# Graph stage: TensorE transposes h_whole in place of a contiguous copy, and two engines' loops are written out

## The chip, the cores and the metric

The kernel runs on one core of one Trainium2 chip. The metric is the time of one execution on the device in microseconds (us), the median of three runs.

## What is computed

The input x has 32 batches of 256 nodes with 128 features. A graph network (L0) with an LSTM over windows of 1 to 4 nodes gives h. Then come a residual sum with a layer norm, an edge attention over 256 edges (L1), and a second residual sum with a layer norm. Cut to what matters:

```
h = relu(adj @ (relu(adj @ (x @ Wg0 + bg0)) @ Wg1 + bg1))
for p in 1..4:  h[:, p-1::p] = last hidden state of an LSTM over windows of p nodes of h
x1 = layernorm(x + h)
Xq, Xv = x1 @ W_lin.T, x1 @ W_val.T
e = sum(leaky_relu(Xq[src] + Xq[dst]) * a) + log(adj[src, dst] + eps)
attn = softmax of e over the edges with one src
out = layernorm(x1 + segment_sum(attn * Xv[dst], src) @ W_out.T)
```

The batches are handled in 16 pairs (NK = 16). The heads are 4 of 32 features.

## The kernel before

The program has one instruction stream for each engine, written by hand, and the streams meet only at semaphores: `ge(engine, semaphore, n)` makes an engine wait until the count is n. No scheduler reorders anything. There are four stages one after the other.

1. The first stage (the two graph layers), pair by pair.
2. The LSTM, 33 steps in a fixed order (`STEPS`). Its last steps write `h_whole`, a tile of 128 partitions (features) by 256 nodes by 32 batches of fp32. Within a partition the 32 batches of one node lie side by side, so two nodes of one batch are 32 elements, or 128 bytes, apart. Six node slices are written by GpSimd (L452), the last two jobs by VectorE (L792, `last_states`). The very last job is written in two halves by batch; `last_h` counts 1 for the job before and then 1 for each half.
3. The graph stage, which is where the change is. It is a software pipeline over the 16 pairs. Each engine has a function `graph(i, par)` that does, in iteration i, the steps of different pairs: the rows of pair i, the x1 of pair i-1, and so on down to pair i-7.
4. The rows stage: the attention applied, the output product, the second layer norm, and the stores.

For pair j, the graph stage does the following. I call t(j), y(j), std(j), gather(j) the step of pair j.

- ScalarE copies the pair out of `h_whole` into `h_pair`, which has its 512 elements (2 batches by 256 nodes) side by side (L574, `pair_of`).
- TensorE transposes `h_pair` in four blocks of 128 x 128 into one PSUM bank `ps_t` (L1134, `rows_of`): this is t(j). A transpose loads its block as the weights of the array (a LDWEIGHTS record, PEld) and streams the identity past it. There is one `ps_t`, so t(j) waits for y(j-1).
- VectorE adds x to it (`y`, L904), takes the statistics (`stat` L918, `mv` L935); ScalarE takes the root (`std`, L618); VectorE makes `rstd` (L908) and `x1` (L927).
- ScalarE and GpSimd split x1 into a high and a low part (`x1_hi` L607, `x1_lo` L458); TensorE multiplies them by the `gather` matrix (eight matmuls of 512 columns, gather(j)); ScalarE copies the result (`dst_x` L614, `both_hi` L615), VectorE makes `both_lo` (L940), TensorE the query product `ps_q` and the values `ps_v`, ScalarE `qs` (L598) and `values` (L600), VectorE `lr` (L913), TensorE the head sums (`head_raw`). TensorE's matmuls other than the transposes all have line L1003, that of a helper; they are told apart by their tiles.

In one iteration TensorE issues: gather(i-3), t(i+1), the head sums of pair i-7, and the query and value products of pair i-5. ScalarE issues: `qs` and `values` of pair i-6, `x1_hi` of pair i-2, the copy of pair i+2, `dst_x` and `both_hi` of pair i-4, `std` of pair i. The helper `stages(...)` writes the first and the last iterations out and the middle ones as a hardware loop of two iterations a pass: on ScalarE iterations 8 to 13, on TensorE iterations 10 to 13. Inside the loop, addresses and wait counts come from a register.

Of the kernel before, what the change touches and what calls it, by code (L numbers as in the profile page):

```python
# [19 lines left out]
P = 128  # L20
# [48 lines left out]
def build(nc, x, adjT, adj, layers, WihT, WhhT, bih, bhh, linear, heads, src, ends, out):  # L69
    NK = x.shape[0]  # L70
    B = 2 * NK
    JT = x.shape[3]
    T = JT * P
    D = x.shape[4]
    SK = WihT.shape[1]
# [12 lines left out]
    JW = {1: [32] * 8, 2: [32] * 4, 3: [32, 32, 21], 4: [32, 32]}  # L88
# [5 lines left out]
    def sb(stack, name, shape, dt=F32):  # L94
        return stacks[stack].enter_context(nc.sbuf_tensor(name, shape, dt))
# [11 lines left out]
    ident = sb("all", "ident", [P, P])  # L107
# [68 lines left out]
    h_whole = sb("whole", "h_whole", [P, T, B])  # L176
# [11 lines left out]
    rstd = [sb("edges", f"rstd{i}", [P, 2 * JT]) for i in range(2)]  # L188
    shift = [sb("edges", f"shift{i}", [P, 2 * JT]) for i in range(2)]

    h_pair = [sb("graph", f"h_pair{i}", [P, 2, T]) for i in range(2)]
    y = [sb("graph", f"y{i}", [P, 2 * JT, D]) for i in range(2)]
    x1_hi = [sb("graph", f"x1_hi{i}", [P, 2 * JT, D], F32R) for i in range(2)]
    x1_lo = [sb("graph", f"x1_lo{i}", [P, 2 * JT, D], F32R) for i in range(2)]
# [28 lines left out]
    ps_t = ps[:, 4, :]  # L223
# [10 lines left out]
    def sem(name):  # L234
        return stacks["all"].enter_context(nc.semaphore(name))
# [16 lines left out]
    in_gate, keep_gate, c_ready, tanh_ready = (sem(s) for s in ("in_gate", "keep_gate", "c_ready", "tanh_ready"))  # L252
    h_ready, h_high, h_split, last_h = sem("h_ready"), sem("h_high"), sem("h_split"), sem("last_h")
    sum_ready, last_half = sem("sum_ready"), sem("last_half")
    hp_ready, t_ps, y_ready, stats_ready, mv_ready = (sem(s) for s in ("hp_ready", "t_ps", "y_ready", "stats_ready", "mv_ready"))
    std_ready, rstd_ready, x1_ready, x1_high, x1_split = (sem(s) for s in ("std_ready", "rstd_ready", "x1_ready", "x1_high", "x1_split"))
    gv_ps, both_high, dst_ready, both_split = (sem(s) for s in ("gv_ps", "both_high", "dst_ready", "both_split"))
    q_ps, q_ready, lr_ready = sem("q_ps"), sem("q_ready"), sem("lr_ready")
# [7 lines left out]
    def ge(eng, s, value):  # L266

        if isinstance(value, int) and value <= 0:
            return
        eng.wait_ge(s, value)  # L270
# [5 lines left out]
    def stages(eng, n, last, head, body, ahead=0):  # L276

        for i in range(head):
            body(i, i % 2)
        stop = n - ahead - (n - ahead - head) % 2  # L280
        with eng.Fori(head, stop - 1, 2) as i:
            body(i, head % 2)
            body(i + 1, (head + 1) % 2)
        for i in range(stop, n + last):
            body(i, i % 2)

    def valid(j, n=NK):
        return not isinstance(j, int) or 0 <= j < n
# [48 lines left out]
    SUMS = len(JW[SK]) * (SK - 1)  # L337
# [57 lines left out]
    def _(pool):  # L395
# [12 lines left out]
        def first(i, par):  # L408
# [5 lines left out]
            if valid(i - 4):  # L414
# [5 lines left out]
                nc.gpsimd.tensor_tensor(wlo[:, c], raw[:, c], whi[:, c].bitcast(F32), ALU.subtract).then_inc(wl_split, 1)  # L420

        stages(pool, NK, 4, 6, first)


# [29 lines left out]
        def graph(i, par):  # L454
            if valid(i - 2):
# [3 lines left out]
                                        x1_hi[par][:, :, :].bitcast(F32), ALU.subtract).then_inc(x1_split, 1)  # L459

        stages(pool, NK, 2, 4, graph)

        attn_k = attn[:, :, :, :].rearrange("p (k b) j h -> p k (b j h)", b=2)
# [27 lines left out]
    def _(act):  # L491
# [13 lines left out]
        def first(i, par):  # L505
# [18 lines left out]
            if valid(i - 4):  # L524
                act.wait_ge(h2_ps, i - 3)
                nc.scalar.activation(hT_hi[:, :, bass.ds((i - 4) * 2, 2)].rearrange("f t b -> f b t"),
                                     ps_h2[par].rearrange("f (b t) -> f b t", b=2), ACT.Relu).then_inc(h2_high, 1)

        stages(act, NK, 4, 6, first)

        def tanh_cell(m):
# [13 lines left out]
        for n, st in enumerate(STEPS):  # L545
            p, s, nw, par = st["p"], st["s"], st["nw"], n % 2
# [21 lines left out]
            if not starts_at(n + 1):  # L568
                tanh_cell(n)

        def pair_of(j, par):

            ge(act, t_ps, j - 1)
            nc.scalar.copy(h_pair[par][:, :, :], h_whole[:, :, bass.ds(j * 2, 2)].rearrange("f t b -> f b t")  # L574
                           ).then_inc(hp_ready, 1)


        act.wait_ge(sum_ready, SUMS)
        act.wait_ge(last_h, len(JW[SK]))
        pair_of(0, 0)  # L580
        pair_of(1, 1)

        act.wait_ge(last_h, len(JW[SK]) + 1)


# [3 lines left out]
        def exponentials(h):  # L589
            act.wait_ge(soft_dve, SOFT_SHIFTED[h])  # L590
            nc.scalar.activation(ex[:, :], top[:, :], ACT.Exp).then_inc(soft_act, 1)

        def graph(i, par):
            if valid(i - 6):
                act.wait_ge(q_ps, i - 5)

                ge(act, lr_ready, i - 7)
                nc.scalar.copy(qs[par][:, :, :].rearrange("p b e -> p (b e)"), ps_q).then_inc(q_ready, 1)  # L598
                act.wait_ge(v_ps, i - 5)
                nc.scalar.copy(values[:, bass.ds(i - 6, 1)].rearrange("p k g d -> p (k g d)"), ps_v).then_inc(v_ready, 1)  # L600
            if isinstance(i, int) and i == SHIFT_AT + 1:
                exponentials(0)
            if valid(i - 2):

                act.wait_ge(x1_ready, i - 1)
                ge(act, gv_ps, i - 3)
                nc.scalar.copy(x1_hi[par][:, :, :], x1[:, bass.ds(i - 2, 1)].rearrange("p k g d -> p (k g) d")).then_inc(x1_high, 1)  # L607
            if valid(i + 2):
                pair_of(i + 2, par)
            if valid(i - 4):  # L610

                act.wait_ge(gv_ps, i - 3)
                ge(act, v_ps, i - 5)
                nc.scalar.copy(dst_x[par][:, :, :], ps_gv[par][:, :, E:2 * E]).then_inc(dst_ready, 1)  # L614
                nc.scalar.copy(both_hi[par][:, :, :], ps_gv[par][:, :, 0:E]).then_inc(both_high, 1)  # L615
            if valid(i):
                act.wait_ge(mv_ready, i + 1)
                nc.scalar.activation(std[par][:, :], mv[par][:, :, 1], ACT.Sqrt, bias=eps_ln[:, :]).then_inc(std_ready, 1)  # L618

        stages(act, NK, 6, 8, graph, ahead=2)  # L620

        exponentials(1)

# [377 lines left out]
    def _(pe):  # L1001
        def mm(out_, lhsT, rhs, start, stop):
            return nc.tensor.matmul(out_, lhsT, rhs, start=start, stop=stop, skip_group_check=True)  # L1003
# [5 lines left out]
        for n, (part, j) in enumerate(terms):  # L1009
            last = mm(ps_h2[0][:, 0:T], ones[:, :], part[:, j, :], n == 0, n == len(terms) - 1)  # L1010
# [115 lines left out]

        def rows_of(j, par):

            pe.wait_ge(hp_ready, j + 1)
            ge(pe, y_ready, j)  # L1130
            for b in range(2):
                for t in range(JT):
                    c = (b * JT + t) * P
                    last = nc.tensor.transpose(ps_t[:, c:c + P], h_pair[par][:, b, t * P:(t + 1) * P], ident[:, :])  # L1134
            last.then_inc(t_ps, 1)

        def graph(i, par):
# [13 lines left out]
            if valid(i + 1):  # L1151
                rows_of(i + 1, 1 - par)
# [46 lines left out]

        for g in range(4):  # L1200
            pe.wait_ge(gate_sb[g], STEPS[-1]["full"] + 1 if g == GATE_F else NS)
        rows_of(0, 0)
        stages(pe, NK, 7, 10, graph, ahead=1)

        turn_scores(1)

# [73 lines left out]
```

## Time and profile before

| | us |
|---|---|
| median of 3 runs (509.64 to 511.19) | 509.7 |
| the profiled execution | 510.39 |
| its span, first to last instruction | 508.5 |
| TensorE matmul busy (PE) | 461.4 (91%) |
| TensorE weight loads busy (PEld) | 388.1 (76%) |
| VectorE busy (DVE) | 374.4 (74%) |
| ScalarE busy (ACT) | 311.2 (61%) |
| GpSimd busy (POOL) | 98.2 (19%) |

The profiled execution is 0.69 us above the median, and 1.9 us of it lie outside the span. The graph stage runs from about 357 to 446 us of the span. "Busy" of PE is a modelled figure, since matmuls are pipelined: whether TensorE is full is read from when the next instruction starts, not from how long one lasts. In a timeline row the bracket gives the idle time ahead of the group and what ended it.

### The profile page before, as it was taken

How to read it: one execution, taken by the hardware profiler on the slowest of the kernel's cores; microseconds unless marked ns; L12 is line 12 of the kernel's file. 1: busy time of each engine (PE TensorE's matmuls, PEld its weight loads, DVE VectorE, ACT ScalarE, POOL GpSimd, SP SyncE). 2: the span in 40 equal slices, each digit the busy share in tenths (PEclk: the TensorE clock that was granted, in tenths of full speed). 3: DMA queues.
4: the chain of work that ended last, by engine and by line, in shares of the span. 5: the costliest groups of instructions: out<-in, count | busy, mean ns of one | idle time of the engine just before them, and what ended most of it. 6: DMA issues, size and time to landing. Idle time of an engine off the chain costs nothing. (4 is left out here: it accounts for less than half of the span.)

```text
span 508.5 us, 7465 instructions
## 1 busy us (share of the span) xinstructions
PE 461.4 (91%) x2418; PEld 388.1 (76%) x2418; DVE 374.4 (74%) x767; ACT 311.2 (61%) x446; POOL 98.2 (19%) x105
## 2 busy tenths in 40 slices
PE   5999996989979899999999999998379999988992
PEld 5999895767857677778798878876268888977992
DVE  2777776399584867867667776546799999688886
ACT  4767655477646475464646445554768786624897
POOL 3454565000000000000000113201132232123330
PEclk9999999798999999999999999999579999989996
DMA  6612210000000000000000000000112120000223
GB/s 191 213 54 62 55 49 1 1 0 0 1 0 0 1 1 1 0 2 0 0 1 0 2 1 1 0 1 1 62 63 59 46 62 0 2 2 0 97 95 139
DMA packets 8522, 16.09 MB, mean 32 GB/s; under 512 B 1456, under 2 KB 1840, under 8 KB 8240
## 3 DMA queue, kind: packets, MB, share of 16 engines
q1 hardware_dynamic: 8496, 15.75, 9.6%
q8 instruction: 15, 0.25, 0.2%
q14 instruction: 11, 0.09, 0.1%
HBM read 11.56 MB, written 4.19 MB: 31 GB/s over the span
## 5 line engine op out<-in xcount | busy, mean ns | idle before, releaser
L563 ACT ACTIVATE gate<-ps,bias_gate 128x1024 f32<-128x1024 f32 (+1 forms) x115 | 119.4, 1085 | 79.6 <-PE ps L1003 78.9
L1003 PE MATMUL ps<-hT_hi,wl_hi 128*128 128x512 f32 (+1 forms) x230 | 75.1, 409 | 11.0 <-ACT gate L563 6.7
L1003 PE MATMUL ps<-hT_hi,wl_lo 128*128 128x512 f32 (+1 forms) x230 | 73.6, 402 | 0.0
L1003 PE MATMUL ps<-hT_lo,wl_hi 128*128 128x512 f32 (+1 forms) x230 | 69.9, 404 | 0.0
L452 POOL TENSOR_TENSOR h_whole<-hT_hi,hT_lo 128x1024 f32<-128x1024 f32 x6 | 15.0, 2501 | 254.0 <-PE ps L1003 254.0
L1003 PEld LDWEIGHTS ps<-hT_hi,wl_hi 128*128 128x128 f32 x230 | 43.1, 194 | 25.4 <-ACT gate L563 10.9
L808 DVE TENSOR_TENSOR gate<-gate,tanh_c 128x1024 f32<-128x1024 f32 (+1 forms) x31 | 37.2, 1200 | 31.2 <-ACT tanh_c L542 31.0
L1003 PEld LDWEIGHTS ps<-hT_lo,wl_hi 128*128 128x128 f32 x230 | 44.0, 193 | 11.1
L1003 PEld LDWEIGHTS ps<-hT_hi,wl_lo 128*128 128x128 f32 x230 | 44.0, 193 | 11.0
L775 DVE TENSOR_TENSOR gate<-gate 128x1024 f32<-128x1024 f32 (+1 forms) x16 | 19.5, 1216 | 42.3 <-ACT gate L563 42.3
L542 ACT ACTIVATE tanh_c<-cell 128x1024 f32<-128x1024 f32 (+1 forms) x24 | 24.4, 1018 | 29.4 <-DVE cell L773 15.2
L1003 PE MATMUL ps<-h_rec_hi,wl_hi 128*128 128x512 f32 (+1 forms) x128 | 38.6, 382 | 0.1
L1003 PE MATMUL ps<-h_rec_hi,wl_lo 128*128 128x512 f32 (+1 forms) x128 | 38.4, 381 | 0.0
L1003 PE MATMUL ps<-h_rec_lo,wl_hi 128*128 128x512 f32 (+1 forms) x128 | 35.7, 380 | 0.0
L458 POOL TENSOR_TENSOR x_lo<-x,x_hi 128x512 fp32r<-128x512 f32 x16 | 20.8, 1300 | 63.2 <-ACT x_hi L607 63.2
L1003 PE MATMUL ps<-scatter,vs 128*128 128x256 f32 x128 | 31.7, 396 | 0.0
L927 DVE TENSOR_SCALAR x<-y,mv,rstd 128x128 f32<-128x128 f32 (+1 forms) x64 | 29.1, 515 | 0.0
L1003 PEld LDWEIGHTS ps<-h_rec_hi,wl_hi 128*128 128x128 f32 x128 | 23.7, 188 | 5.3 <-DVE h_rec_hi L811 0.6
L412 POOL TENSOR_TENSOR x_lo<-xs,x_hi 128x512 fp32r<-128x512 f32 x16 | 20.7, 1292 | 35.2 <-ACT x_hi L503 35.2
L1003 PEld LDWEIGHTS ps<-h_rec_hi,wl_lo 128*128 128x128 f32 x128 | 23.8, 188 | 4.6
L1003 PEld LDWEIGHTS ps<-h_rec_lo,wl_hi 128*128 128x128 f32 x128 | 23.7, 188 | 4.5
L1003 PEld LDWEIGHTS ps<-scatter,vs 128*128 128x128 f32 x128 | 24.4, 200 | 3.1
(161 smaller groups left out, 968.4 us busy)
## 6 DMA issues: line engine op xcount, KB each, us to landing
xs<-in_x SPq DMA_DIRECT2D x32, 256.0 KB, 2.6
out<-res SPq DMA_DIRECT2D x14, 256.0 KB, 2.0
wl_raw<-in_WihT SPq DMA_DIRECT2D x1, 1024.0 KB, 5.0
wl_raw<-in_WhhT SPq DMA_DIRECT2D x1, 1024.0 KB, 4.9
out<-res_last SPq DMA_DIRECT2D x2, 256.0 KB, 2.0
adjT_raw<-in_adjT SPq DMA_DIRECT2D x1, 256.0 KB, 2.7
adj_raw<-in_adj SPq DMA_DIRECT2D x1, 256.0 KB, 2.9
layers_raw<-in_layers SPq DMA_DIRECT2D x1, 192.5 KB, 4.0
```

The costliest lines, as they stand in the source:

```text
L412: nc.gpsimd.tensor_tensor(x_lo[par][:, :, :, :], xs[par][:, :, :, :], x_hi[par][:, :, :, :].bitcast(F32), ALU.subtract).then_inc(x_split, 1)
L452: nc.gpsimd.tensor_tensor(whole, hi.bitcast(F32), lo.bitcast(F32), ALU.add).then_inc(sum_ready, 1)
L458: nc.gpsimd.tensor_tensor(x1_lo[par][:, :, :], x1[:, bass.ds(i - 2, 1)].rearrange("p k g d -> p (k g) d"), x1_hi[par][:, :, :].bitcast(F32 ...
L542: nc.scalar.activation(flat(tanh_c[par], st["nw"]), flat(cell_of(st, par), st["nw"]), ACT.Tanh).then_inc(tanh_ready, 1)
L563: nc.scalar.activation(flat(gate[g][par], nw), ps[:, 2 * g:2 * g + 2, 0:nw * HB], GATE_FUNC[g], bias=bias_gate[:, p - 1, r:r + 1]).then_in ...
L775: nc.vector.tensor_tensor(gg, gi, gg, ALU.mult).then_inc(in_gate, 1)
L808: nc.vector.tensor_tensor(go, go, th, ALU.mult).then_inc(h_ready, 1)
L927: last = nc.vector.tensor_scalar(dst_rows[:, g, :], y[1 - par][:, g, :], mv[1 - par][:, g, 0:1], rstd[1 - par][:, g:g + 1], ALU.subtract, ...
L1003: return nc.tensor.matmul(out_, lhsT, rhs, start=start, stop=stop, skip_group_check=True)
```

## The change

`h_pair`, its copies and its semaphore go. TensorE's transposes read their blocks straight out of `h_whole`, so each weight load takes 128 elements that lie 128 bytes apart. Ahead of the first one TensorE now waits for all of `h_whole`. On ScalarE and TensorE the graph stage's loop is written out in full (`straight`); VectorE and GpSimd keep their loops.

```diff
-    h_pair = [sb("graph", f"h_pair{i}", [P, 2, T]) for i in range(2)]
...
+    def straight(n, last, body):
+
+        for i in range(n + last):
+            body(i, i % 2)
...
-        def pair_of(j, par):
-
-            ge(act, t_ps, j - 1)
-            nc.scalar.copy(h_pair[par][:, :, :], h_whole[:, :, bass.ds(j * 2, 2)].rearrange("f t b -> f b t")
-                           ).then_inc(hp_ready, 1)
-
-
-        act.wait_ge(sum_ready, SUMS)
-        act.wait_ge(last_h, len(JW[SK]))
-        pair_of(0, 0)
-        pair_of(1, 1)
-
         act.wait_ge(last_h, len(JW[SK]) + 1)
...
-            if valid(i + 2):
-                pair_of(i + 2, par)
...
-        stages(act, NK, 6, 8, graph, ahead=2)
+        straight(NK, 6, graph)
...
         def rows_of(j, par):
 
-            pe.wait_ge(hp_ready, j + 1)
             ge(pe, y_ready, j)
...
-                    last = nc.tensor.transpose(ps_t[:, c:c + P], h_pair[par][:, b, t * P:(t + 1) * P], ident[:, :])
+                    last = nc.tensor.transpose(ps_t[:, c:c + P], h_whole[:, t * P:(t + 1) * P, bass.ds(j * 2 + b, 1)].rearrange("f t b -> f (t b)"), ident[:, :])
...
+        pe.wait_ge(sum_ready, SUMS)
+        pe.wait_ge(last_h, len(JW[SK]) + 1)
         rows_of(0, 0)
-        stages(pe, NK, 7, 10, graph, ahead=1)
+        straight(NK, 7, graph)
```

ScalarE's queue where the LSTM ends and the graph stage begins, before (a table load is put in by the compiler ahead of a function that needs another table; Ln for `log_adj`, Sqrt for `std`):

```order
L574 COPY h_pair<-h_whole 128x512 [waits last_h,sum_ready]
L574 COPY h_pair<-h_whole 128x512
L587 ACT_TABLE_LOAD [waits graph_dve]
L587 ACTIVATE log_adj<-adj_edge 128x2 [waits last_h]
L574 COPY h_pair<-h_whole 128x512 [waits t_ps]
L618 ACT_TABLE_LOAD
L618 ACTIVATE std<-mv,eps_ln 128x4 [waits mv_ready]
L574 COPY h_pair<-h_whole 128x512 [waits t_ps]
```

and now:

```order
L579 ACT_TABLE_LOAD [waits graph_dve]
L579 ACTIVATE log_adj<-adj_edge 128x2 [waits last_h]
L608 ACT_TABLE_LOAD
L608 ACTIVATE std<-mv,eps_ln 128x4 [waits mv_ready] x2
L599 CAST x_hi<-x 128x512 [waits x1_ready]
L608 ACTIVATE std<-mv,eps_ln 128x4 [waits mv_ready]
```

Between the last `tanh_c` and the first `std` three copies have gone, and the two table loads follow each other with only `log_adj` between them.

TensorE's queue at the same place, before:

```order
L1134 MATMUL ps<-ident,h_pair 128x128 [waits gate_sb3,gate_sb2,hp_ready,gate_sb1,gate_sb0]
L1134 MATMUL ps<-ident,h_pair 128x128 x3
L1134 MATMUL ps<-ident,h_pair 128x128 [waits y_ready,hp_ready]
L1134 MATMUL ps<-ident,h_pair 128x128 x3
L1134 MATMUL ps<-ident,h_pair 128x128 [waits y_ready,hp_ready]
```

and now:

```order
L1123 MATMUL ps<-ident,h_whole 128x128 [waits gate_sb3,sum_ready,gate_sb2,last_h,gate_sb1,gate_sb0]
L1123 MATMUL ps<-ident,h_whole 128x128 x3
L1123 MATMUL ps<-ident,h_whole 128x128 [waits y_ready]
L1123 MATMUL ps<-ident,h_whole 128x128 x3
L1123 MATMUL ps<-ident,h_whole 128x128 [waits y_ready]
```

The transposes stand where they stood, and each group waits for one semaphore less; the first now waits for `last_h` and `sum_ready` itself.

## Rows read from the trace of the kernel before

**Rows 1.** the graph stage by stretches: engine busy us (records), granted clock, DMA share, GB/s
```profile
core 0: us, PE busy (x) PEld busy (x) DVE busy (x) ACT busy (x) POOL busy (x), PEclk, DMA share, GB/s
357.00:362.00 5.00, 2.17 (x8) 1.43 (x8) 3.10 (x12) 4.69 (x6) 0.00 (x0) 0.52 0.06 5
...
387.00:425.00 38.00, 38.00 (x245) 33.72 (x246) 38.00 (x128) 30.04 (x55) 10.43 (x8) 1.00 0.18 49
```

**Rows 2.** timeline of TensorE, steady stretch: start us, us, engine, line, operation
```profile
391.69 0.71 PE L1003 MATMUL ps<-gather,x_hi 128*128 128x512 f32 x2
...
393.63 0.60 PE L1134 MATMUL ps<-ident,h_pair 128*128 128x128 f32 x4
394.07 0.95 PE L1003 MATMUL ps<-head_raw,lr 128*128 128x4 f32 x8
...
396.47 0.71 PE L1003 MATMUL ps<-gather,x_hi 128*128 128x512 f32 x2
...
420.51 0.71 PE L1003 MATMUL ps<-gather,x_hi 128*128 128x512 f32 x2
```

**Rows 3.** the same timeline, TensorE's weight loads
```profile
393.40 0.59 PEld L1134 LDWEIGHTS ps<-ident,h_pair 128*128 128x128 f32 x4
```

**Rows 4.** TensorE's timeline where the transposes have ended
```profile
425.30 0.71 PE L1003 MATMUL ps<-gather,x_hi 128*128 128x512 f32 x2
...
430.01 0.70 PE L1003 MATMUL ps<-gather,x_hi 128*128 128x512 f32 x2
```

**Rows 5.** timeline of ScalarE at the start of the graph stage
```profile
356.12 1.23 ACT L538 ACTIVATE tanh_c<-cell 128x512 f32<-128x512 f32 x2 [1.20 <-DVE cell L782]
357.63 2.05 ACT L574 COPY h_pair<-h_whole 128x512 f32<-128x512 f32 x2 [0.28 <-DVE h_whole L792]
359.70 1.28 ACT L587 ACT_TABLE_LOAD   x1
360.99 0.20 ACT L587 ACTIVATE log_adj<-adj_edge 128x2 f32<-128x2 f32 x1
...
362.18 1.28 ACT L618 ACT_TABLE_LOAD   x1
363.48 0.30 ACT L618 ACTIVATE std<-mv,eps_ln 128x4 f32<-128x4 f32 x1
```

**Rows 6.** timeline of VectorE over the same stretch
```profile
356.85 1.29 DVE L792 TENSOR_TENSOR h_whole<-gate,tanh_c 128x512 f32<-128x512 f32 x2 [0.17 <-ACT tanh_c L538]
359.97 0.69 DVE L904 TENSOR_TENSOR y<-ps,xs 128x512 f32<-128x512 f32 x1 [1.83 <-PE ps L1134]
...
361.61 0.38 DVE L935 BATCH_NORM_AGGREGATE mv<-stat 128x2 f32<-128x6 f32 x4
361.93 0.69 DVE L904 TENSOR_TENSOR y<-ps,xs 128x512 f32<-128x512 f32 x1
363.81 0.18 DVE L908 RECIPROCAL rstd<-std 128x4 f32<-128x4 f32 x1 [1.18 <-ACT std L618]
```

**Rows 7.** timeline of TensorE over the same stretch
```profile
358.85 1.09 PE L1134 MATMUL ps<-ident,h_pair 128*128 128x128 f32 x4 [5.08 <-ACT h_pair L574]
360.81 1.09 PE L1134 MATMUL ps<-ident,h_pair 128*128 128x128 f32 x4 [0.88 <-DVE y L904]
```

**Rows 8.** timeline of weight loads, cut into narrow windows
```profile
359.09 0.44 PEld L1134 LDWEIGHTS ps<-ident,h_pair 128*128 128x128 f32 x2
...
359.30 0.23 PEld L1134 LDWEIGHTS ps<-ident,h_pair 128*128 128x128 f32 x1
```

**Rows 9.** TensorE's timeline as the pipeline fills
```profile
376.95 0.70 PE L1003 MATMUL ps<-gather,x_hi 128*128 128x512 f32 x2 [2.64 <-DVE both_lo L940]
...
379.91 1.05 PE L1134 MATMUL ps<-ident,h_pair 128*128 128x128 f32 x4
...
386.91 0.70 PE L1003 MATMUL ps<-gather,x_hi 128*128 128x512 f32 x2 [0.36 <-DVE both_lo L940]
```

**Rows 10.** ScalarE by line and shape: busy, mean ns, idle before
```profile
L574 ACT COPY h_pair<-h_whole 128x512 f32<-128x512 f32 x10 | 10.9, 1101 | 0.3 <-DVE h_whole L792 0.3
...
L607 ACT CAST x_hi<-x 128x512 fp32r<-128x512 f32 x10 | 6.2, 616 | 0.0
```

More of the change, by code:

```diff
@@ L254, in build @@
     sum_ready, last_half = sem("sum_ready"), sem("last_half")
-    hp_ready, t_ps, y_ready, stats_ready, mv_ready = (sem(s) for s in ("hp_ready", "t_ps", "y_ready", "stats_ready", "mv_ready"))
+    t_ps, y_ready, stats_ready, mv_ready = (sem(s) for s in ("t_ps", "y_ready", "stats_ready", "mv_ready"))
     std_ready, rstd_ready, x1_ready, x1_high, x1_split = (sem(s) for s in ("std_ready", "rstd_ready", "x1_ready", "x1_high", "x1_split"))
```

## The prediction

> **What bounds the kernel now.** I read the stretches first, then the timelines engine by engine, at the three places where the change can act: where the graph stage starts, where its pipeline fills, and where it runs steadily.
>
> In the steady stretch, 387 to 425 us, TensorE and VectorE both show 38.00 us busy of 38.00 and ScalarE 30.04 [rows 1]. A busy TensorE proves nothing, so look at its starts. The reader is to see the first gather matmuls of two iterations at 391.69 and 396.47, so an iteration takes 4.78 us, and no idle bracket in between. The transposes take the place from 393.63 to 394.07: 0.44 us for four, 0.11 each [rows 2]. Their weight loads begin one after another from 393.40 and last 0.59 us in all [rows 3]; the first lies wholly beside the last gather matmul, and the other three set the pace at 0.11 us a load. So TensorE is full here. VectorE is hardly behind: in the first iteration without transposes TensorE still takes 4.71 us (425.30 to 430.01) [rows 4], 0.37 more than 4.78 less 0.44 would give, so there it waits for VectorE. ScalarE, from which the change takes most, has 21% to spare. Taking work off it in this stretch gives nothing; adding work to TensorE costs in full.
>
> At the start it is another picture. The last write of `h_whole` ends at 356.85 + 1.29 = 358.14 [rows 6]. ScalarE does two copies from 357.63, then loads Ln at 359.70, takes the logarithm, copies again, loads Sqrt at 362.18, and gives std(0) at 363.48 + 0.30 [rows 5]. TensorE starts t(0) at 358.85, released by the copy; y(0) follows at 359.97 and mv(0) is there at 361.99, but VectorE then idles 1.18 us for std(0) until 363.81 [rows 6, 7]. So ScalarE's queue sets the time of this start.
>
> **Part 1, the start of the stage: a gain of 1.75 us.** TensorE now waits for the last write, 358.14, and by the old distance between release and start begins at about 358.23, 0.62 us earlier than 358.85. Then t(0) takes its 1.09 us and y(0) starts at 359.35, ends at 360.04; t(1) follows as before at once, 360.11 + 1.09 = 361.20 [rows 6, 7]. mv(0) comes at 361.37. ScalarE has only two table loads and the logarithm: from 357.35, the end of `tanh_c`, the Ln load ends near 358.7, the logarithm at 358.9, the Sqrt load at 360.2 [rows 5]. Nothing holds it when mv(0) comes, so std(0) ends at 361.7. y(1) runs from 361.37 to 362.06 on VectorE, and `rstd` follows there, at 362.06 in place of 363.81: 1.75 us earlier. From here VectorE has its own work queued behind this instruction, and the whole pipeline moves by that much.
>
> This takes the strided weight loads as free at this place. The granted clock is 0.52 here, close to the lower level of 1.2 GHz [rows 1], and two loads start 0.21 us apart (359.09 and 359.30) [rows 8], twice the warm 0.11. A load that is slowed to 0.21 by its reads would be no longer than that.
>
> **Part 2, the strided loads in the steady stretch: a cost of 2.56 us.** No row shows TensorE reading weights with a gap between elements. The lower bound is the row of contiguous loads, 0.11 us. The nearest rows of a strided read are ScalarE's: `h_pair` out of `h_whole` takes 1101 ns for 512 elements and the contiguous `x_hi` 616 [rows 10], so the gap of 128 bytes costs ScalarE 0.95 ns an element, and it reads one in 2.15 ns. At that pace 128 elements take 0.28 us, the upper bound. Between them I take 0.21: it is about a doubling, which is what ScalarE shows, and with 1.7 ns an element it lies below ScalarE's pace. It is the choice on which the sign hangs.
>
> The Trainium skill says the same in general: in "Advanced Engine Details and Errata", section "SBUF Cachelines", an access that goes to a new 16-byte line each time pays a penalty, and at least two hits on a line are needed to absorb the latency. ScalarE's two rows agree; whether it holds for weight loads no row here shows. It gives no time; with ScalarE's factor the sum is the one below, and without any penalty it would be 2.19 us less.
>
> With 0.21, the first load of a group (0.21) still fits beside the last gather matmul, which starts at 393.40 with the load and ends its stream at 393.63 [rows 2, 3]. The other three cost 0.107 more each: 0.32 us for t(j). Which t(j) count? The gather at 386.91 waited 0.36 us for `both_lo` [rows 9], so t(7) ahead of it is hidden. t(6) at 379.91 still runs on a slow clock (1.05 us for four against 0.60) [rows 9, 2], where 0.21 is what a load takes anyway. t(0) to t(5) lie beside VectorE's queue. There remain t(8) to t(15), in the iterations from 386.91 to 425.30: 8 x 0.32 = 2.56 us. The same delay lets VectorE get ahead, so TensorE won't wait at 430.01, and 0.37 us come back (4.71 less 4.34) [rows 4].
>
> **Part 3, nothing.** Of the 16 copies on ScalarE, 14 lie where it is not the bound; those of the start are in part 1. Should TensorE and VectorE ever be faster than ScalarE, they would be worth 1.1 us an iteration. The loops: in the steady stretch the starts from 396.47 to 420.51 are 5 iterations in 24.04 us, 4.81 each, and four of these are in TensorE's loop; against 4.78 straight [rows 2], that is 0.03 us x 4, about 0.1 us, too little to enter. The added wait for the whole of `h_whole` is inside part 1; behind it on TensorE only t(1) and the gathers are queued, which depend on t(0) anyway.
>
> **The sum.** -1.75 + 2.56 - 0.37 = +0.44 us. On the profiled execution: 510.39 + 0.44 = 510.8. That execution is 0.69 above the median of the runs, so the prediction for the median is 509.7 + 0.4 = 510.1 us, no change that counts: about 0.3%, 1.5 us, is what a measurement of this kernel can tell from none.
>
> **The rivals.**
>
> *The strided loads cost nothing more than contiguous ones.* For it: even at the full clock a load takes 0.83 ns an element, while a gather matmul of 512 columns streams one in 0.45 ns (393.40 to 393.63) [rows 2, 3], so a load asks little of the memory and may hide a slower read. Against it: ScalarE asks still less and is slowed. Then part 2 and the 0.37 fall away and 509.7 - 1.75 = 508.0 us. The Trainium skill has a rule for it: "TensorE: Matmul & The Clock Gate", section "LDWEIGHTS (loading the stationary operand)", makes the time depend on the number of columns alone. The trace's contiguous 0.11 us agrees with its figure of 128/1.2 = 107 ns; no row shows a gap in the pattern. Chance 0.31.
>
> *The loads cost more, and the kernel is slower.* One mechanism, the slow read, at ScalarE's pace of 0.28 us: the first load sticks out 0.05 us beyond the gather matmul, the other three cost 0.17 each, so 0.56 for t(8) to t(15) is 4.5 us, and t(0) and t(1) with four loads each lose 0.07 a load, 0.5 us, of the gain at the start. -1.75 + 0.5 + 4.5 - 0.4 = +2.85, 512.6 us. If instead a load doubles at either clock, t(0) and t(1) lose 0.86 each (all of part 1) and t(6) 0.8: +3.0, 512.7 us. It decides from 0.25 us a warm load, where the cost passes the gain by 1.5 us. Chance 0.23.
>
> *The gain at the start does not arrive,* since VectorE or TensorE is held there by something that ScalarE's queue hid, or a later start of the fast clock eats it: 509.7 + 2.2 = 511.9 with the forecast's loads. Chance 0.08.
>
> **How the numbers follow.** The forecast has 0.38, with a range of its own from 509.3 to 511.1 (loads from 0.18 to 0.23 us). Of the free loads nearly all lies past 0.3% (508.2). The range for 8 in 10 is 507.6 to 512.9. Faster 0.27; same 0.43: the forecast's bulk, some of the free case and of the third; slower 0.30: the second rival, most of the third and a little of the forecast.
>
> **What the new profile would show.** First `rstd` near 362.1 in place of 363.8, and the Sqrt load over before mv(0). Weight loads of `h_whole` of about 0.24 us on the record against 0.14, at steps of 0.21. Steady iterations of 5.1 us in place of 4.78, with TensorE still without idle brackets and VectorE with some. If the steps are 0.11 and the iteration stays at 4.8, the first rival holds; above 5.2, the second. What would make the sum wrong beside the load's price is a different bound in the fill, 364 to 387 us, which I take as moved and not changed.

## The result

The changed kernel takes 505.56 us (505.32 to 506.91, 6 runs) against 509.69 us: a ratio of 0.9921, 95% interval 0.9903 to 0.9939, so 4.1 us faster. I had forecast 510.1 us in a range from 507.6 to 512.9. The result lies below that range, and more came than even the rival of the free loads gave (508.0). The same kernel in a second set gave 505.52 us beside 509.76, ratio 0.9925 (0.9902 to 0.9948).

The profiled execution took 505.41 us, 503.6 of them in the span. First the steady stretch. The window row of the changed kernel (columns as in [rows 1]), its TensorE timeline and its weight loads there answer to [rows 1 to 3]:

```profile
383.00:421.00 38.00, 38.00 (x248) 34.17 (x247) 38.00 (x129) 22.37 (x48) 10.50 (x8) 1.00 0.18 49
```

```profile
391.70 0.71 PE L993 MATMUL ps<-gather,x_hi 128*128 128x512 f32 x2
...
393.66 0.60 PE L1123 MATMUL ps<-ident,h_whole 128*128 128x128 f32 x4
394.10 0.95 PE L993 MATMUL ps<-head_raw,lr 128*128 128x4 f32 x8
...
396.50 0.71 PE L993 MATMUL ps<-gather,x_hi 128*128 128x512 f32 x2
```

```profile
393.42 0.64 PEld L1123 LDWEIGHTS ps<-ident,h_whole 128*128 128x128 f32 x4
```

An iteration is 396.50 - 391.70 = 4.80 us, and the four transposes still take 0.44 us, 393.66 to 394.10. So the reads with a gap of 128 bytes cost nothing. One thing did change in the records of the single loads. The rows by tile give minimum, median and maximum in ns, of `h_whole` in the changed kernel:

```profile
L1123 PEld LDWEIGHTS ps<-ident,h_whole x64: 185/192/231, 356.8 to 417.8; 128*128 128x128 f32 x64
```

and of `h_pair` in the kernel before:

```profile
L1134 PEld LDWEIGHTS ps<-ident,h_pair x64: 137/140/231, 358.8 to 422.7; 128*128 128x128 f32 x64
```

A load is recorded as 192 ns in place of 140, but the next one starts after the same 0.11 us, so the length of the record is no price. ScalarE lost 7.7 us of work in 38 us, to no effect here: VectorE and TensorE show 38.00 busy as before.

Next the start of the stage: ScalarE, VectorE and TensorE of the changed kernel, answering to [rows 5 to 7].

```profile
354.70 1.23 ACT L542 ACTIVATE tanh_c<-cell 128x512 f32<-128x512 f32 x2 [1.20 <-DVE cell L772]
355.95 1.28 ACT L579 ACT_TABLE_LOAD   x1
357.24 0.20 ACT L579 ACTIVATE log_adj<-adj_edge 128x2 f32<-128x2 f32 x1
357.46 1.28 ACT L608 ACT_TABLE_LOAD   x1
360.05 0.30 ACT L608 ACTIVATE std<-mv,eps_ln 128x4 f32<-128x4 f32 x1 [1.30 <-DVE mv L925]
```

```profile
355.43 1.29 DVE L782 TENSOR_TENSOR h_whole<-gate,tanh_c 128x512 f32<-128x512 f32 x2 [0.16 <-ACT tanh_c L542]
358.00 0.69 DVE L894 TENSOR_TENSOR y<-ps,xs 128x512 f32<-128x512 f32 x1 [1.27 <-PE ps L1123]
...
359.63 0.38 DVE L925 BATCH_NORM_AGGREGATE mv<-stat 128x2 f32<-128x6 f32 x4
...
360.51 0.17 DVE L898 RECIPROCAL rstd<-std 128x4 f32<-128x4 f32 x1
```

```profile
356.87 1.09 PE L1123 MATMUL ps<-ident,h_whole 128*128 128x128 f32 x4 [4.52 <-DVE h_whole L782]
358.74 1.12 PE L1123 MATMUL ps<-ident,h_whole 128*128 128x128 f32 x4 [0.78 <-DVE y L894]
```

The last write of `h_whole` ends at 355.43 + 1.29 = 356.72. From there t(0) starts 0.15 us later (0.71 before), y(0) 1.28 later (1.83), and the first `rstd` 3.79 later (5.67). That is the 1.88 us of part 1, for which I had 1.75. Both table loads are over before std(0) is asked for; ScalarE now idles 1.30 us for VectorE there.

Then the fill, TensorE of the changed kernel, answering to [rows 9]:

```profile
371.33 0.60 PE L1123 MATMUL ps<-ident,h_whole 128*128 128x128 f32 x4
373.73 0.70 PE L993 MATMUL ps<-gather,x_hi 128*128 128x512 f32 x2 [1.80 <-DVE both_lo L930]
...
377.61 0.71 PE L993 MATMUL ps<-gather,x_hi 128*128 128x512 f32 x2
```

gather(2) at 373.73 waits for `both_lo` as before, but its eight matmuls and all behind them are done sooner: gather(3) follows 3.88 us later, where before it followed 5.46 us later. The rows of before show why, TensorE's timeline as the pipeline fills:

```profile
373.71 0.60 PE L1134 MATMUL ps<-ident,h_pair 128*128 128x128 f32 x4
...
378.21 1.05 PE L1003 MATMUL ps<-gather,x_hi 128*128 128x512 f32 x2
...
382.41 0.71 PE L1003 MATMUL ps<-gather,x_hi 128*128 128x512 f32 x2
```

After t(5), which was still fast (0.60 us for four), TensorE idled 2.64 us, and then the granted clock fell in the middle of gather(2). Two matmuls take 1.05 us there, against 0.64 at full clock, until the clock rose again ahead of gather(3). In the changed kernel the idle time was 1.80 us and the clock stayed up. So 1.58 us lie in the fill, where I had expected none.

And 1.42 us lie ahead of anything that was changed: the last write of `h_whole` came at 356.72 in place of 358.14. The windows at the start of the LSTM, TensorE alone, changed kernel first, before second:

```profile
core 0: us, PE busy (x), PEclk, DMA share, GB/s
87.00:90.00 3.00, 1.68 (x13) 1.00 0.00 0
90.00:93.00 3.00, 3.00 (x12) 1.00 0.00 0
93.00:96.00 3.00, 3.00 (x20) 1.00 0.00 0
```

```profile
87.00:90.00 3.00, 1.68 (x9) 0.58 0.00 0
90.00:93.00 3.00, 3.00 (x8) 0.50 0.00 0
93.00:96.00 3.00, 3.00 (x12) 0.78 0.00 0
```

Before, the LSTM began at the lower level of the clock (0.50 of full speed is 1.2 GHz) and stayed there until about 94 us; in the changed kernel it began at 2.4 GHz. No instruction of that stage differs. The first matmul of the LSTM also starts at another time (changed kernel first, before second):

```profile
89.94 0.71 PE L993 MATMUL ps<-hT_hi,wl_hi 128*128 128x512 f32 x2 [1.32 <-ACT hT_hi L530]
```

```profile
89.16 1.19 PE L1003 MATMUL ps<-hT_hi,wl_hi 128*128 128x512 f32 x2 [1.32 <-ACT hT_hi L526]
```

The spans, then, differ by 4.9 us: 1.42 ahead of the stage, 1.88 at its start, 1.5 in the fill (21.60 against 23.10 us from the first `rstd` to gather(4)), and 0.1 in all that follows. This is one execution of each. The experiments ask which of the three belong to the change.

### The profile page after: what moved, and what is told of

Read it like the earlier page. It is cut to its first block and busy times, and to the rows that moved or that the text cites. A ratio compares the mean times of both kernels' runs of the same rounds, so it can differ in the third digit from the quotient of the medians.

```text
span 503.6 us, 7362 instructions
## 1 busy us (share of the span) xinstructions
PE 458.9 (91%) x2418; PEld 387.1 (77%) x2418; DVE 374.2 (74%) x767; ACT 294.5 (58%) x430; POOL 98.2 (19%) x105
```

## The experiments

Each was run with the kernel before beside it on the same chip. "After the write" below counts from the end of the last write of `h_whole`, in the one profiled execution. That execution is not always near the median: e4's took 510.77 us, f1's 504.80 and h3's 507.80. "Filler" means an idle matmul, whose result nothing reads.

| kernel | median us | ratio to before (95%) | first rstd after the write | gather(3) after the write |
|---|---|---|---|---|
| before (profiled) | 509.69 | 1 | 5.67 | 24.27 |
| changed | 505.56 | 0.9921 (0.9903 to 0.9939) | 3.79 | 20.89 |
| changed, second set | 505.52 | 0.9925 (0.9902 to 0.9948) | 3.79 | 20.88 |
| e1: loops written out only | 508.75 | 0.9978 (0.9960 to 0.9996) | 5.65 | 22.68 |
| e2: changed, copies kept | 508.77 | 0.9971 (0.9954 to 0.9988) | 5.99 | 23.01 |
| e3: copies from pair 6 on | 506.71 | 0.9931 (0.9905 to 0.9956) | 3.78 | 20.88 |
| e4: copies for pairs 0 to 5 | 508.84 | 0.9983 (0.9965 to 1.0001) | 5.66 | 24.25 |
| f1: changed, 17 fillers at the start | 506.09 | 0.9942 (0.9921 to 0.9964) | 3.38 | 20.46 |
| f2: before, 9 fillers ahead of gather(2) | 508.21 | 0.9978 (0.9963 to 0.9992) | 5.66 | 22.69 |
| f3: changed, fillers in all gaps | 505.24 | 0.9927 (0.9907 to 0.9948) | 3.38 | 20.47 |
| f4: changed, 6 fillers ahead of gather(2) | 505.87 | 0.9936 (0.9916 to 0.9957) | 3.79 | 20.88 |
| h1: before, fillers at both places | 508.40 | 0.9976 (0.9957 to 0.9995) | 5.66 | 22.71 |
| h2: changed, fillers at both places | 505.89 | 0.9922 (0.9901 to 0.9944) | 3.78 | 20.86 |
| h3: changed, fillers at LSTM and start | 505.73 | 0.9922 (0.9900 to 0.9945) | 3.37 | 22.01 |
| k2: strided for pairs 0 and 1 alone | 506.65 | 0.9930 (0.9908 to 0.9952) | 4.26 | 21.29 |
| k3: before, 3 fillers early | 509.57 | 0.9995 (0.9980 to 1.0011) | 5.66 | 24.23 |
| k4: changed, 3 fillers early | 505.95 | 0.9926 (0.9905 to 0.9948) | 3.79 | 20.88 |

**e1, the loops alone.**

```diff
-        stages(act, NK, 6, 8, graph, ahead=2)
+        straight(NK, 6, graph)
...
-        stages(pe, NK, 7, 10, graph, ahead=1)
+        straight(NK, 7, graph)
```

> The kernel before with its ScalarE and TensorE loops of the graph stage written out, copies and contiguous transposes kept. My theory (the gain is the start of the stage, plus a faster granted clock while the pipeline fills; the loops are worth nothing): 509.6 us, within 0.5 us of before. Rival (the straight code brings a part of the 4.1 us): at or below 508.6 us.

508.75 us, 1.2 below the 509.96 of its own set: outside my 0.5 us of 509.6 and short of the rival's 508.6 by a little. The interval, 0.9960 to 0.9996, leaves out 1. The trace has the start unchanged (5.65) and the steady iterations too; from the write on it differs from before only in that gather(2) ran at full clock:

```profile
376.60 0.70 PE L1008 MATMUL ps<-gather,x_hi 128*128 128x512 f32 x2 [2.13 <-DVE both_lo L945]
...
380.47 0.71 PE L1008 MATMUL ps<-gather,x_hi 128*128 128x512 f32 x2
```

The gap was 2.13 us this time and gather(3) follows gather(2) by 3.87 us, as in the changed kernel. The code of TensorE's queue is that of before up to here. So gather(2) can run at full clock without the change. Whether written-out loops make that commoner, this one trace can't say. Ahead of the write its clock differed too: the LSTM began at full clock, and the write came at 357.79, 0.35 us sooner than before.

**e2, the copies kept.** The copies stay in ScalarE's queue, and TensorE doesn't wait for them in the graph stage; it waits for the last write of `h_whole`, as in the changed kernel, and for all copies only ahead of the rows stage. The diff here and in the next group is against e1.

```diff
+            ge(act, hp_ready, j - 1)
             nc.scalar.copy(h_pair[par][:, :, :], h_whole[:, :, bass.ds(j * 2, 2)]...
...
-            pe.wait_ge(hp_ready, j + 1)
...
-                    last = nc.tensor.transpose(ps_t[:, c:c + P], h_pair[par][:, b, t * P:(t + 1) * P], ident[:, :])
+                    last = nc.tensor.transpose(ps_t[:, c:c + P], h_whole[:, t * P:(t + 1) * P, ...], ident[:, :])
```

> The changed kernel with all 16 copies still issued on ScalarE at their old places, while TensorE reads h_whole by strided loads and waits for no copy. My theory: ScalarE's queue (copies and table loads ahead of the first std) sets the start, so the first rstd stays at 5.7 us after the last write of h_whole and the time is that of before, 509.7 us, give or take the granted clock of the fill (1.5 us). Rival (the gain is that t(0) and t(1) no longer wait for a copy): about 506 us, with rstd at 3.8 us after that write.

508.77 us. TensorE starts t(0) 0.15 us after the write, just as in the changed kernel, and it brings nothing: the first `rstd` comes 5.99 us after it, since ScalarE's queue is as full as before:

```profile
357.15 2.24 ACT L580 COPY h_pair<-h_whole 128x512 f32<-128x512 f32 x2 [0.28 <-DVE h_whole L798]
...
360.81 1.20 ACT L580 COPY h_pair<-h_whole 128x512 f32<-128x512 f32 x1
362.02 1.28 ACT L624 ACT_TABLE_LOAD   x1
363.32 0.30 ACT L624 ACTIVATE std<-mv,eps_ln 128x4 f32<-128x4 f32 x1
```

std(0) ends at 363.62, 5.96 us after the write (before 5.64): the two copies took 2.24 us in place of 2.05 and the third 1.20, for a reason that no run shows. So ScalarE's queue held the start, and an earlier t(0) alone is worth nothing: the rival falls. Once the copies are gone, std(0) waits 1.30 us for mv(0), so that the earlier t(0) counts as well; no run takes the copies away and leaves t(0) late, so how the 1.88 us divide is open. The median is 0.9 us under my 509.7, and in the trace gather(2) ran at full clock again, which fits.

**e3 and e4, the copies moved.** A condition on the pair j in `pair_of` and `rows_of` picks copies and contiguous loads, or none and strided ones.

```diff
+            if not (j >= 6):          # e4: j < 6
+                return
...
+                    block = h_pair[par][:, b, t * P:(t + 1) * P] if j >= 6 else h_whole[...]
```

> Strided transposes and no copies for pairs 0 to 5, copies and contiguous transposes for pairs 6 to 15, loops written out. My theory: the whole gain is made before pair 6 and the later copies hide on ScalarE, so 505.6 us, within 0.6 us of the changed kernel. Rival (a relieved ScalarE pays in the steady stretch too): 507 to 509 us.

> The opposite: copies and contiguous transposes for pairs 0 to 5, strided transposes without copies for pairs 6 to 15. My theory: strided loads cost nothing and the saved copies bring nothing there, so the time is that of before, 509.7 us, within 0.6 us, with a steady iteration of 4.79 us. Rival of the relieved ScalarE: 506 to 508 us. If strided loads cost anything that the other gain had covered: above 511 us.

e3 gave 506.71 us, 1.15 above the first set of the changed kernel where I had allowed 0.6; but its traced stage matches the changed kernel's to 0.02 us, with all copies of the steady stretch back on ScalarE (its LSTM began at the low clock). e4 gave 508.84, 0.3 us below the 509.1 at which my 0.6 ends, and its interval holds 1. Its steady stretch has strided loads and saves ten copies:

```profile
392.24 0.71 PE L1010 MATMUL ps<-gather,x_hi 128*128 128x512 f32 x2
...
394.19 0.61 PE L1143 MATMUL ps<-ident,h_whole 128*128 128x128 f32 x4
394.63 0.95 PE L1010 MATMUL ps<-head_raw,lr 128*128 128x4 f32 x8
...
397.04 0.71 PE L1010 MATMUL ps<-gather,x_hi 128*128 128x512 f32 x2
```

4.80 us an iteration, 0.44 for the transposes. Neither strided loads nor copies are worth anything in this stretch. And e4 shows the slow gather(2) of before:

```profile
377.49 0.89 PE L1010 MATMUL ps<-gather,x_hi 128*128 128x512 f32 x2 [2.72 <-DVE both_lo L947]
...
382.94 0.71 PE L1010 MATMUL ps<-gather,x_hi 128*128 128x512 f32 x2
```

after a gap of 2.72 us; gather(3) follows 5.45 us later, as before, though t(6) has strided loads.

**f1 to f4, idle matmuls.** `fill(n, bank)` multiplies the gather matrix (512 columns) by ones into a bank that nothing reads, n times. f2 and f4 have

```diff
+            if isinstance(i, int) and i == 5:
+                fill(9, 7)            # f4: 6
             if valid(i - 3):
                 pe.wait_ge(x1_split, i - 2)
```

and f1 has, ahead of t(0),

```diff
+        pe.wait_ge(gate_sb[GATE_I], NS)
+        fill(17, 0)
```

f3 has both, and `fill` of 3, 3, 8 and 5 at the head of `graph(i, par)` for i from 0 to 3.

> The kernel before with 9 idle matmuls on TensorE in the gap ahead of gather(2), nothing else changed. Theory (1.5 us of the gain is the clock that falls in that gap in some executions of before and never in the changed kernel): gather(3) comes 22.7 us after the last write of h_whole in place of 24.3, and the median falls from 509.9 to about 509.0, the slow executions above 510.5 becoming rare. Rival (the fill is faster for the copies that are gone): the time and gather(3) stay as before.

508.21 us beside 509.26, 1.05 us less where I had said 0.9, and the trace is as forecast. TensorE of f2:

```profile
373.80 2.30 PE L1003 MATMUL ps<-gather,ones 128*128 128x512 f32 x9
376.77 0.70 PE L1003 MATMUL ps<-gather,x_hi 128*128 128x512 f32 x2 [0.68 <-DVE both_lo L940]
...
380.65 0.71 PE L1003 MATMUL ps<-gather,x_hi 128*128 128x512 f32 x2
```

gather(3) follows gather(2) by 3.88 us. None of its 12 executions is above 509.1 us, while 9 of the 17 of before beside it are. There is more work, and the time is less.

> The changed kernel with 6 idle matmuls ahead of gather(2) alone, the partner of the same edit on the kernel before. Theory (the changed kernel never meets gather(2) on a low clock): no change, 505.6 us, gather(3) at 20.9 us after the last write of h_whole. Rival (it does in some executions): about 0.7 us faster.

505.87 us and gather(3) at 20.88 us after the write, no change. So with fillers ahead of gather(2) in both kernels the medians are 2.3 us apart (508.21 and 505.87), in place of 4.1.

> The changed kernel with 17 idle matmuls (512 columns of the gather matrix against ones, into a free bank) on TensorE while it waits for the last LSTM writes. Theory (the granted clock is low at the start because TensorE idled): t(0) and t(1) take 0.60 us in place of 1.09, the first rstd comes 0.5 us earlier, 3.3 us after the last write of h_whole, time 0.3 to 0.6 us under the changed kernel (505.6), about 505.1. Rival (the four transposes are slow there for their reads, not for the clock): 1.09 us stays and the time too.

```profile
352.12 4.01 PE L993 MATMUL ps<-gather,ones 128*128 128x512 f32 x17
356.81 0.69 PE L1128 MATMUL ps<-ident,h_whole 128*128 128x128 f32 x4 [0.67 <-DVE h_whole L782]
```

t(0) takes 0.69 us in place of 1.09, so it is the clock that makes it slow and not its reads, and the first `rstd` comes 0.41 us earlier in the trace. The median, 506.09 where I had forecast 505.1, doesn't show it.

> The changed kernel with idle matmuls in all gaps of the start and the fill: 17 ahead of t(0), 3, 3, 8 and 5 after t(1) to t(4), 6 ahead of gather(2). Theory: the start gains 0.5 us as in the run with 17 alone, and the rest of the fill nothing, since VectorE sets it: 505.1 us. Rival (TensorE's low clock sets the fill): 503.5 to 504.5 us.

505.24 us; gather(3) at 20.47, as in f1 (20.46), though every matmul of the fill now ran fast. So TensorE's clock doesn't set the fill as long as gather(2) isn't slow: gather(2) waits for `both_lo` of VectorE, here 1.33 us. No run here can be told from the changed kernel as faster: the interval of f3, 0.9907 to 0.9948, holds the 0.9921 of the changed kernel.

**h1 to h3, fillers at the LSTM's start.** `fill_first` is the same filler on the adjacency matrix; h1 (on the kernel before) and h2 (on the changed one) have 9 and 6 ahead of gather(2) besides, h3 the 17 ahead of t(0).

```diff
+            if isinstance(i, int) and i == NK + 2:
+                fill_first(7)
...
+        fill_first(5)
         for s in (z_split, h1_sum, u_sum, h2_high):
             pe.wait_ge(s, NK)
```

With them ran the changed kernel once more, unedited, the first of these expectations.

> The changed kernel once more, for its spread. Theory (the change is worth 1.9 us, a further 0.7 us on average comes from the clock ahead of gather(2), and the rest of the 4.1 us is chance in the clock at the LSTM's start, 87 to 96 us, ahead of anything changed): a median near 506.5, with executions in groups near 505.4 and 506.9. Rival (all 4.1 us belong to the change): 505.4 to 505.6 us again, beside a before of 509.7.

> The kernel before with idle matmuls that keep the clock up at the LSTM's start (7 and 5 in the last two gaps of the first stage) and ahead of gather(2) (9). Theory: the last write of h_whole comes near 356.7 us, gather(3) 22.7 us after it, 507.1 to 507.5 us, with a spread under 1 us. Rival (the gap between the groups of executions is not the clock at these two places): spread and median as before.

> The changed kernel with the same fillers at the LSTM's start and 6 ahead of gather(2). Theory: the last write near 356.7 us, gather(3) 20.9 us after it, 505.4 us, 1.9 us under the kernel before with both fillers. Rival (the change gives more than its start): 3 us or more under it.

> The changed kernel with the fillers at the LSTM's start and the 17 ahead of t(0): the best that the experiments point to. Theory: 505.4 less the 0.4 us that the 17 gave at the first rstd, 505.0 us. Rival (more matmuls ahead of the clocked part gain nothing or delay real work): 505.5 us or more.

The second set of the changed kernel gave 505.52 us, which is what the rival had said and not my 506.5; its executions are 505.2 to 505.6 four times, 506.3 and 507.0. My view that the rest of the 4.1 us is chance has this against it. h1 and h2 missed, by 0.9 us (508.40, and a spread of 3.5 us where I had said under 1) and by 0.5 us. The last write came at 357.36 and 357.46, not near 356.7, for the clock that stayed up at 87 us was low at 111 to 114 us, after the next wait:

```profile
111.00:114.00 3.00, 3.00 (x8) 0.52 0.00 0
```

This row is h1's; in h2 the granted clock was 0.57 and in e1, which has no fillers, 0.70. The two kernels lie 2.5 us apart, between my 1.9 and the rival's 3; in the traces 1.85 of it is there by gather(3) and 0.85 comes later. That part is not the change's: f2, whose code from there on is h1's, takes 125.85 us from gather(3) to the end of its span, and h1 126.73. h3 is no better than the changed kernel. Its gather(2) ran slowly after 2.73 us of idling, and gather(3) came 22.01 us after the write:

```profile
374.55 0.84 PE L993 MATMUL ps<-gather,x_hi 128*128 128x512 f32 x2 [2.73 <-DVE both_lo L930]
```

TensorE was done earlier there, waited longer for VectorE and then lost the clock. This is the one trace in which the changed kernel's fill had that fault too.

**k2 to k4.** k2 is e3 with a limit of 2 in place of 6. k3 and k4 add, on TensorE,

```diff
+            if isinstance(i, int) and i == 3:
+                for _ in range(3):
+                    mm(ps[:, 7, :], ones[:, :], adjT_hi[...], True, True)
```

to the first stage of the kernel before and of the changed one.

> Loops written out; only pairs 0 and 1 are transposed from h_whole by strided loads, pairs 2 to 15 keep copies (the copy of pair 2 stands between the logarithm and the first std as before). Theory (two of three copies ahead of the first std gone): std(0) is held by the copy of pair 2 and the Sqrt load until about 4.9 us after the last write, so the first rstd comes 4.9 to 5.2 us after it in place of 5.7 and the time falls by 0.5 to 0.8 us from that of before with loops written out (508.75), to about 508.1. Rival (what counts is that t(0) and t(1) wait for no copy): the whole 1.9 us, 506.9.

506.65 us: most of the gain from a change of two pairs. My 508.1 was 1.5 us too high, and the time is near the rival's 506.9. The trace lies between the two: the first `rstd` comes 4.26 us after the write, sooner than my 4.9 to 5.2 and later than the changed kernel's 3.79. ScalarE of k2:

```profile
357.89 1.28 ACT L594 ACT_TABLE_LOAD   x1 [0.95 <-DVE h_whole L799]
...
359.29 1.05 ACT L581 COPY h_pair<-h_whole 128x512 f32<-128x512 f32 x1
360.36 1.28 ACT L625 ACT_TABLE_LOAD   x1
361.66 0.30 ACT L625 ACTIVATE std<-mv,eps_ln 128x4 f32<-128x4 f32 x1
```

Its Ln load waits for the write, one copy follows, and std(0) ends at 361.96, 4.23 us after the write; in the changed kernel, where it waited for mv(0) alone, 3.63. That is 0.6 us, and 0.47 of it reach the first `rstd`.

> The kernel before with 3 idle matmuls on TensorE in iteration 3 of the first stage, which can only delay it, by up to 0.7 us. Theory (whether the clock drops at the LSTM's start, 87 to 96 us, hangs on when that start comes, not on the change): if it then starts at 89.7 us or later the last write of h_whole comes up to 1.4 us earlier although work was added, and executions below 508 us appear. Rival (phase plays no part): the time is that of before or up to 0.7 us longer, 509.7 to 510.4, in the same groups.

> The changed kernel with the same 3 idle matmuls. Theory: its groups move likewise, the one at 505.4 gets rarer or commoner but the distance to the kernel before with the same matmuls stays 1.9 to 3.4 us. Rival (the group at 505.4 is a property of the changed program): median 505.5 again.

In k3 the trace does what I expected: the LSTM begins at 89.72 us (89.16 before), at full clock, and the last write ends 1.64 us sooner, at 356.50:

```profile
90.00:93.00 3.00, 3.00 (x13) 1.00 0.00 0
```

```profile
355.21 1.29 DVE L792 TENSOR_TENSOR h_whole<-gate,tanh_c 128x512 f32<-128x512 f32 x2 [0.17 <-ACT tanh_c L538]
```

So the kernel before can have these 1.4 us as well. The time doesn't show them: 509.57, no change, and no execution fell below 508 us, where I had expected some. In this trace gather(2) was slow (24.23). k4 gave 505.95, with three of six executions between 505.4 and 505.7, and 3.6 us below k3, a little more than my 1.9 to 3.4.

## Why the prediction was wrong

**Part 1, the start, was right.** 1.88 us measured against 1.75, by the steps that were given: t(0) released by the write, y(0) 0.55 earlier, both table loads done before mv(0). e2 shows that ScalarE's queue held the start; e4 and e3 that the first six pairs carry the gain, and k2 that pairs 0 and 1 carry 1.4 us of it.

**Part 2 failed: the price of a strided load.** I took 0.21 us a load, by ScalarE's factor; it is 0.11, the contiguous pace. At the low clock the gap costs next to nothing either: t(0) and t(1) take 1.09 and 1.12 us, against 1.09 and 1.09 before. All 2.56 us of cost and the 0.37 that it gave back are nil, which moves the sum from +0.44 to -1.75. ScalarE needs 2.15 ns an element with the gap; TensorE's loads need 0.86 (0.11 us for 128). The argument that I had written down for the rival, that a load asks little of the memory (0.83 ns an element against 0.45 in a matmul's stream), fits this; no run separates it from other reasons. The rule of the Trainium skill ("Advanced Engine Details and Errata", "SBUF Cachelines") doesn't hold for these loads; the rule of "TensorE: Matmul & The Clock Gate", "LDWEIGHTS (loading the stationary operand)", by columns alone, does: the trace agrees, with 0.11 us beside its 107 ns.

**Part 3 was right for the traces and not for the times.** The copies of the steady stretch and its loops bring nothing there: 4.80 us an iteration in e4 as in the changed kernel. But I had put the loops at 0.1 us, "too little to enter", and e1, e2 and e4, which write them out and keep the first copies, have medians of 508.75, 508.77 and 508.84 against 509.96. Their 36 executions are 0.9 us below the 29 of before on average (508.92 and 509.81). Likewise the 12 executions of e3 and k2 lie 0.7 us above the 12 of the changed kernel (506.58 and 505.87). From the write on the traces show nothing of either: without its 1.58 us of slow gather(2), before needs 148.78 us from there to the end of its span and e1 148.81, and e3 needs 146.91 beside the changed kernel's 146.88.

**What the sum lacked: the clock in the fill.** I wrote that the stretch from 364 to 387 us is "moved and not changed". It had 1.5 us of a slow gather(2) in it. A sign of it stood in my own group: 2.64 us of idling ahead of gather(2), and then t(6) at 1.05 us [rows 9]. I read t(6)'s slow clock as a property of the place, and it was one execution's. Of the five traces with copies for the first pairs and no fillers in that gap, three have it (before, e4, k3: gaps of 2.62 to 2.72 us), two don't (e1 and e2: 2.13 and 2.16). Of the seven with the early start and no such fillers (changed twice, e3, f1, k2, k4, h3) only h3 has it. With the earlier start t(5) begins 2.40 us ahead of gather(2) in place of 3.24, and in those six the gaps are 1.47 to 1.93 us. How long the gap is hangs on when TensorE's clock rises before it: gather(2) starts 18.81 us after the write both in before and in e1, while t(5) starts 15.57 us after it in before and 16.07 in e1, where the granted clock was 0.60 and 0.53 from 366 to 372 us. The trace and the times of f2 show that fillers take the slow gather(2) away; that the change makes it rare rests on these few traces. At three in five it is an estimated 0.9 us of the mean, and the fillers of f2 gave 1.05.

**What stays open.** 1.88 and about 1 us are 2.9 of the 4.1. The profiled pair has the rest in the clock ahead of the stage, in code that is the same; why it stays in the medians isn't shown. The traces sort by when the first matmul of the LSTM starts (h1 to h3, with fillers there, left out):

| traces | LSTM starts at | granted clock, 90 to 93 us | and 111 to 114 us | last write ends at |
|---|---|---|---|---|
| changed (both sets), f1, k3, k4 | 89.72 to 89.94 | 1.00 | 0.84 to 0.90 | 356.50 to 356.81 |
| e1, e2, k2 | 89.21 to 89.45 | 1.00 | 0.69 to 0.72 | 357.66 to 357.79 |
| before, e3, e4, f2, f3, f4 | 88.75 to 89.16 | 0.50 | 1.00 | 357.62 to 358.69 |

So it is the moment of the LSTM's start that goes with the last write, and not the kernel: f3 and f4 are changed kernels and k3 is a kernel before. Still, of the five traces of the changed kernel whose first stage is unedited three start late, and of the seven others (before, e1 to e4, f2, k2) none does. Whether that is chance or something in the program, such as its length, no run shows. In time, 8 of the 12 executions of the changed kernel lie at 505.2 to 505.6 us, as do its two traced ones. Of the 29 of before beside e1 to e4 only three lie under 508.5 and none under 507.9, while both places at full clock would give 510.39 - 1.58 - 1.42 = 507.4. It may be that before nearly always loses at one place or the other, but the traces don't settle it: before and e4 lost at both, k3 only at gather(2), and e1 and e2 only ahead of the write.

## What to carry to other kernels

Ahead of a stage's steady part, list what stands in each engine's queue before its first needed result: the copies ahead of the first `std` were worth 1.9 us with the wait of t(0) that went with them, and ten copies where the engine had slack were worth nothing in the traces. Before pricing a slower operand pattern by another engine's rows, ask what pace this engine needs; here ScalarE's factor did not carry over. And where a timeline shows TensorE idling and then running slowly, treat the slow part as something that can go away, with a chance and a size of its own, and not as the length of that work.

## What the runs showed of the hardware

- A weight load of 128 fp32 elements that lie 128 bytes apart starts its successor after 0.11 us, as a contiguous one does; only the recorded length grew, from 140 to 192 ns.
- Idle matmuls can make a kernel faster or leave it the same: the nine of f2, 2.30 us on the record, saved 1.05 us. Where the clock stays up at one wait, it can fall at the next, with fillers (h1, h2: 0.52 and 0.57 granted in 111 to 114 us) and without (e1: 0.70).
- In the first set of the changed kernel the executions lie in two groups that the mean granted clock tells apart: 505.3 to 505.6 us at 0.972 to 0.975, 506.8 and 506.9 at 0.968 and 0.965. In the kernel before the mean doesn't tell them apart: 508.07 and 510.35 us both have 0.971.
- When the same first stage ended 0.8 us later (LSTM from 89.94 in place of 89.16 us), the last write of the LSTM came 1.42 us sooner, with a granted clock of 1.00 in place of 0.50 from 90 to 93 us; in k3 a start 0.56 us later went with a last write 1.64 us sooner.
